# A two-layer graph network on one core: last stage by single tiles, and stores, loads and clears moved between the stages

## The edit

- The last stage goes through single tiles in slots: in one slot the engines work on tiles 0 to 4 places apart. Output rows are stored by tile, the copies of the type rows are gone, and the factors' ring has four slots instead of two.
- The end rows of layer 1 have 15 slots, stored by five in one DMA; those of layer 0 stay at four, stored one at a time.
- The typed output of layer 0 no longer waits for the table's last stores; GpSimd waits for them in the regroup stage, and there clears the sums, which VectorE did at the start of layer 1's edges.
- The zeros of the joint table are stored from slot 3 of the typed output instead of in the regroup stage.
- Both merges' keys are loaded at the start of their edge stage. In the merge, the group matrix is built after the scans and the target rows after the scaling. GpSimd sends 18 words in layer 0's merge instead of 14.

```diff
...
+        self.table_stored = [own(f"table_stored{u}") for u in range(2)]
+        self.joint_zeroed = own("joint_zeroed")
+    def wait_table(self, eng):
+        for u in range(2):
+            eng.wait_ge(self.table_stored[u], 32 * ((NT + 1 - u) // 2))
     def send_words(self, nc, count):
...
-            for r in ROWS:
-                sp.dma_start(g.joint[0:N, :].rearrange("(t p) w -> p t w", p=P)[r],
-                             zero[r, :].unsqueeze(1).to_broadcast([r.stop - r.start, NT, SUMW])).then_inc(zeroed, 16)
...
-            sp.wait_ge(zeroed, 32)
+            sp.wait_ge(acc_zero, 1)
         @block.gpsimd
         def _(pool):
@@ -651,6 +653,8 @@
                 nc.gpsimd.indirect_dma_start(
                     out=word[:, b, :], out_offset=None, in_=g.words[:, :],
                     in_offset=bass.IndirectOffsetOnAxis(ap=g.rowi[:, b:b + 1], axis=0)).then_inc(words_loaded[b], 16)
+            g.wait_table(pool)
+            nc.gpsimd.memset(flat(g.acc_ends[:, :, :]), 0.0).then_inc(acc_zero, 1)
         @block.tensor
...
@@ -1114,7 +1117,8 @@
 HOTA = 3
 METAR = 4
 METAR1 = 6
-ENDR = 4
+ENDS_GROUP = (1, 5)
+ENDS_SLOTS = (4, 3)
 SUMS = 3
...
         MW = 2 * EW if layer == 0 else EW
         ring = METAR if layer == 0 else METAR1
+        per, slots = ENDS_GROUP[layer], ENDS_SLOTS[layer]
+        ENDR = per * slots
         scale = DK ** -0.5 if layer == 0 else 1.0
         kv = sb("kv", [128, KVRING, 2, KVW], FP)
...
             load_flags(0)
+            mk.load(sp, g)
             for k in range(SLOTS_ALL):
...
@@ -1258,11 +1265,13 @@
                     sp.dma_start(g.stat[1, b], total[:, b % 2, 0:EW:EW - 1], allow_slow_non_contiguous=True) \
                         .then_inc(stat_stored[b % 2], 16)
                 j = at_slot(k, END)
-                if j is not None:
+                if j is not None and j % per == per - 1:
+                    u = (j // per) % slots
                     sp.wait_ge(ends_ready, j + 1)
-                    sp.dma_start(g.sums[j], ends[P:P + 2, j % ENDR, :]).then_inc(ends_stored[j % ENDR], 16)
-            for u in range(ENDR):
-                sp.wait_ge(ends_stored[u], 16 * (STEPS // ENDR))
+                    sp.dma_start(g.sums[j - per + 1:j + 1].rearrange("k e w -> e k w"),
+                                 ends[P:P + 2, u * per:(u + 1) * per, :]).then_inc(ends_stored[u], 16)
+            for u in range(slots):
+                sp.wait_ge(ends_stored[u], 16 * ((STEPS // per + slots - 1 - u) // slots))
             for u in range(2):
                 sp.wait_ge(stat_stored[u], 32 * (NB // 2))
@@ -1288,8 +1297,8 @@
                 j = at_slot(k, END)
                 if j is not None:
                     act.wait_ge(sum_ready, j + 1)
-                    if j >= ENDR:
-                        act.wait_ge(ends_stored[j % ENDR], 16 * (j // ENDR))
+                    if j >= ENDR and j % per == 0:
+                        act.wait_ge(ends_stored[(j // per) % slots], 16 * (j // ENDR))
                     nc.scalar.copy(ends[96:PE_ROWS, j % ENDR, :], psA[j % SUMS][96:PE_ROWS, 0:SUMW]).then_inc(ends_ready, 1)
...
@@ -1370,8 +1379,8 @@
         @block.vector
         def _(dve):
             t = Tally(dve, dve_own)
-            t.done(nc.vector.memset(flat(g.acc_ends[:, :, :]), 0.0))
             if layer == 0:
+                t.done(nc.vector.memset(flat(g.acc_ends[:, :, :]), 0.0))
                 t.done(nc.vector.memset(kv[:, :, :, 2 * D:2 * D + 1], 1.0))
...
@@ -1532,7 +1541,29 @@
                 in_chain(k, 3, weights)
-def merge_phase(nc, g, layer, table, load_ahead):
+class MergeKeys:
+    def __init__(self, ctx, nc, layer):
+        sb = lambda name, shape, dt: sbuf(ctx, nc, f"k{layer}_" + name, shape, dt)
...
+    def load(self, sp, g):
+        if self.layer == 1:
+            sp.dma_start(self.key4[:, :], g.keys[1].partition_broadcast(H)).then_inc(self.loaded, 16)
+        sp.dma_start(self.keyr[:, :], g.keys[0].partition_broadcast(EP)).then_inc(self.loaded, 16)
+        for a, cols in enumerate((self.keyc, self.linkc)[0:1 + self.layer]):
+            for n in range(2):
+                sp.dma_start(cols[:, n, :], g.keys[a][1 - n:1 - n + ENDS].rearrange("(c p) -> p c", p=EP),
+                             allow_slow_non_contiguous=True).then_inc(self.loaded, 16)
...
@@ -1583,12 +1610,6 @@
         @block.sync
         def _(sp):
...
             for n in range(2):
                 sp.dma_start(stat[:, n, :].rearrange("h (b w) -> h b w", b=NB),
                              g.stat[n].rearrange("b (h k) e -> h b (k e)", h=H)).then_inc(stat_loaded, 16)
@@ -1601,7 +1622,7 @@
             nc.gpsimd.iota(dump[:, :], pattern=[[EP, EC]], base=(2 - layer) * N, channel_multiplier=1,
                            allow_small_or_imprecise_dtypes=True).then_inc(dump_ready, 1)
             if layer == 0:
-                g.send_words(nc, 14)
+                g.send_words(nc, 18)
...
@@ -1638,29 +1659,12 @@
         @block.vector
         def _(dve):
             t = Tally(dve, dve_own)
-            dve.wait_ge(keys_loaded, 64 + 32 * layer)
+            dve.wait_ge(mk.loaded, 48 * (1 + layer))
             t.done(nc.vector.memset(link[:, :], 0.0))
...
-            t.done(nc.vector.tensor_tensor(lead[:, :], keyr[:, 1:1 + ENDS], keyr[:, 0:ENDS], ALU.not_equal))
...
-            ins.then_inc(group_ready, 1)
...
-            dve.sem_inc(to_ready, 1)
             dve.wait_ge(stat_loaded, 32)
...
@@ -1672,6 +1676,12 @@
             t.done(nc.vector.tensor_tensor_scan(fwd[:, :], link[:, 0:ENDS], part[:, :], 0.0, ALU.mult, ALU.add))
             t.done(nc.vector.tensor_tensor_scan(total[:, ::-1], link[:, ENDS:0:-1], fwd[:, ::-1], 0.0, ALU.mult, ALU.max))
             dve.sem_inc(total_ready, 1)
+            t.done(nc.vector.tensor_tensor(lead[:, :], keyr[:, 1:1 + ENDS], keyr[:, 0:ENDS], ALU.not_equal))
+            t.done(nc.vector.scalar_tensor_tensor(lead[:, :], keyr[:, 1:1 + ENDS], 9.0, lead[:, :], ALU.add, ALU.mult))
+            t.done(nc.vector.tensor_scalar(lead[:, :], lead[:, :], -9.0, None, ALU.add))
+            for c in range(EC):
+                ins = nc.vector.tensor_scalar(group[:, c, :], lead[:, :], keyc[:, 0, c:c + 1], None, ALU.is_equal)
+            ins.then_inc(group_ready, 1)
             dve.wait_ge(cols_ready, 1)
             c2 = coef[:, :, :].rearrange("p c h -> p (c h)")
             t.done(nc.vector.reciprocal(c2, psC[0:EP, EC * H:2 * EC * H]))
@@ -1684,6 +1694,17 @@
                 x = rows[:, c, 0:D].rearrange("p (h e) -> p h e", h=H)
                 ins = nc.vector.tensor_tensor(x, x, coef[:, c, :].unsqueeze(2).to_broadcast([EP, H, DK]), ALU.mult)
             ins.then_inc(scaled, 1)
+            t.done(nc.vector.tensor_tensor(leadc[:, :], keyc[:, 0, :], keyc[:, 1, :], ALU.not_equal))
...
+            dve.sem_inc(to_ready, 1)
 class Types:
@@ -1884,7 +1905,9 @@
         rel_in_psum = sem("rel_in_psum")
         rel_by_dve = sem("rel_by_dve")
         rel_by_act = sem("rel_by_act")
-        stored = [sem(f"stored{u}") for u in range(2)]
+        stored = g.table_stored
+        zero = sb("zero", [P, SUMW], FP)
+        zero_ready = sem("zero_ready")
         block = ctx.enter_context(nc.Block())
         v0t = g.kv0[0:N, :].rearrange("(t p) d -> p t d", p=P)
         table = g.kv1.rearrange("(t p r) d -> p t (r d)", p=P, r=NR)
@@ -1929,6 +1952,12 @@
             load_group(1)
             for s in range(NT + LATE + 1):
+                if s == 3:
+                    sp.wait_ge(zero_ready, 1)
+                    for r in ROWS:
+                        sp.dma_start(g.joint[0:N, :].rearrange("(t p) w -> p t w", p=P)[r],
+                                     zero[r, :].unsqueeze(1).to_broadcast([r.stop - r.start, NT, SUMW])) \
+                            .then_inc(g.joint_zeroed, 16)
                 if s == LATE:
                     sp.wait_ge(bias_ready, 1)
                     ty.store_rows(sp, g, types_saved)
@@ -1957,8 +1986,7 @@
             sp.wait_ge(x1_stored, 32 * NIT)
             for u in range(NU):
                 sp.wait_ge(h_stored[u], 32 * NIT)
-            for u in range(2):
-                sp.wait_ge(stored[u], 32 * ((NT + 1 - u) // 2))
+            sp.wait_ge(g.joint_zeroed, 32)
...
@@ -1966,6 +1994,7 @@
         @block.gpsimd
         def _(pool):
+            nc.gpsimd.memset(zero[:, :], 0.0).then_inc(zero_ready, 1)
...
-            for i in range(NIT):
-                sp.wait_ge(result_ready, i * NU + NU)
+            for a in range(NT):
+                sp.wait_ge(result_ready, a + 1)
                 for r in ROWS:
-                    sp.dma_start(outt[r, bass.ds(i * NU, NU), :], z[r, :, :]).then_inc(stored, 16)
-            sp.wait_ge(stored, 32 * NIT)
+                    sp.dma_start(outt[r, a:a + 1, :], z[r, a % NU:a % NU + 1, :]).then_inc(stored[a % NU], 16)
+            for u in range(NU):
+                sp.wait_ge(stored[u], 32 * NIT)
...
-            def turn(i, number):
-
-                for u in range(NU):
```

(237 more changed lines are left out.)

191 lines of the change are left out of this document (47 added, 144 removed).

## The computation

```python
def _L1_gnn_ref(x, ...):                      # the second layer; the first is alike, with 64 relations on the keys
    k, q, v = (typed_linear(x, W, b).reshape(n, h, dk) for W, b in ((Wk, bk), (Wq, bq), (Wv, bv)))
    k_rel = jnp.einsum('nhd,rhde->rnhe', k, rel_att)
    v_rel = jnp.einsum('nhd,rhde->rnhe', v, rel_msg)
    att = (q[edge_dst] * k_rel[edge_type, edge_src]).sum(-1) * rel_pri[edge_type] / jnp.sqrt(jnp.float32(dk))
    seg = edge_dst * r + edge_type
    ex = jnp.exp(att - amax[seg])
    w = ex / denom[seg]
    hsum = jax.ops.segment_sum(w[:, :, None] * v_rel[edge_type, edge_src], seg, num_segments=S)
    t = (hsum.reshape(n, r, out_dim) * present[..., None]).sum(1) / nrel[:, None]
    trans = typed_linear(t, Wa, ba)
    alpha = jax.nn.sigmoid(skip)[node_type][:, None]
    out = trans * alpha + x * (1.0 - alpha)
    normed = (out - mu) * jax.lax.rsqrt(var + LN_EPS) * ln_g[node_type] + ln_b[node_type]
    return jnp.where(has_msg, normed, x)

h = relu(layernorm(x)); x = x + _L0_gnn_ref(h, ...)
h = relu(layernorm(x)); x = x + _L1_gnn_ref(h, ...)
```

## The kernel as it stood

| what | value |
|---|---|
| time, median of three runs | 2255.96 us (2254.72 to 2263.26) |
| profiled execution | 2263.4 us, span 2261.6 us |
| TensorE matmul busy | 1614.8 us, 71% of the span |
| VectorE busy | 1725.6 us, 76% |
| ScalarE busy | 1240.1 us, 55% |
| GpSimd busy | 1394.6 us, 62% |
| mean granted clock of TensorE | 0.885 of full speed |

### One profiled run, no edit

One profiled execution on the slowest core, in us unless ns is written; L12 is line 12 of the kernel. 1 busy time (PEld: TensorE's weight loads), 2 busy tenths in 40 slices (PEclk: granted clock), 3 DMA queues, 4 the chain that ended last, 5 costly groups with the idle time before them and its releaser, 6 DMA issues. The chain is left out here.

```text
span 2261.6 us, 34499 instructions
## 1 busy us (share of the span) xinstructions
PE 1614.8 (71%) x7665; PEld 1007.8 (45%) x7665; DVE 1725.6 (76%) x3844; ACT 1240.1 (55%) x4389; POOL 1394.6 (62%) x1476
## 2 busy tenths in 40 slices
PE   0575777778777777289999993477777767774576
PEld 0343555555555555144444441254554544442454
DVE  4887999999999999465454433688888978886475
ACT  0231577778787788023233220188888979884222
POOL 0245777777777771577777673677777767650344
PEclk9996788999999998579999997589889989997788
DMA  4536999999999994625453434798999898984501
GB/s 112 154 109 182 203 221 200 233 214 201 238 208 209 225 215 76 165 61 151 139 153 89 130 112 141 196 239 233 216 204 198 221 215 231 206 174 97 124 23 35
DMA packets 195150, 381.94 MB, mean 169 GB/s; under 512 B 54749, under 2 KB 112750, under 8 KB 191578
## 3 DMA queue, kind: packets, MB, share of 16 engines
q0 software_dynamic: 83936, 233.00, 45.1%
q1 hardware_dynamic: 107096, 142.90, 24.3%
q10 hardware_dynamic: 3924, 3.84, 0.8%
HBM read 311.73 MB, written 68.67 MB: 168 GB/s over the span
## 5 line engine op out<-in xcount | busy, mean ns | idle before, releaser
L1212 POOL DMA_INDIRECT g_kv<-kv,idx x880 | 872.9, 992 | 359.9 <-issue 241.9
L1274 ACT ACTIVATE g_kv<-g_kv,g_W 128x64 f32<-128x64 f32 x3408 | 864.5, 334 | 111.6 <-DVE g_W L1499 101.8
L1366 PE MATMUL g_psA<-g_kv,g_hota 128*127 128x257 f32 x1760 | 516.5, 420 | 89.5 <-ACT g_kv L1274 41.4
L1325 PE MATMUL g_psQ<-Qs,g_hot 125*128 x2640 | 421.3, 300 | 145.0 <-DVE g_kv L1421 109.9
L145 POOL DMA_INDIRECT moved<-word_cols,to_cols x392 | 391.0, 998 | 140.2 <-issue 132.7
L1366 PEld LDWEIGHTS g_psA<-g_kv,g_hota 128*127 128x127 f32 x1760 | 326.9, 207 | 169.1 <-DVE g_hota L1438 91.1
L1325 PEld LDWEIGHTS g_psQ<-Qs,g_hot 125*128 125x128 bf16 x2640 | 248.9, 104 | 274.3 <-issue 212.5
L1421 DVE TENSOR_TENSOR g_kv<-g_kv,g_psQ 128x512 f32<-128x512 f32 x440 | 298.6, 679 | 33.7 <-DMA g_kv<-kv,idx 30.8
L1426 DVE TENSOR_REDUCE g_S<-g_kv 128x8 f32<-128x512 f32 x440 | 298.5, 678 | 1.1
L1447 DVE TENSOR_TENSOR acc<-acc,g_psA 127x257 f32 x440 | 182.3, 414 | 74.9 <-ACT g_ends L1293 64.0
L2027 PE MATMUL t_psM<-n_W,t_hm 128*125 128x384 f32 x600 | 235.0, 516 | 0.0
(11 more groups left out here) (341 smaller groups left out, 1742.3 us busy)
## 6 DMA issues: line engine op xcount, KB each, us to landing
g_meta<-meta SPq DMA_DIRECT2D x330, 128.0 KB
kv<-acc SPq DMA_DIRECT2D x13, 1344.0 KB
kv<-Qs SPq DMA_DIRECT2D x12, 1344.0 KB
g_kv<-kv,idx POOLq DMA_INDIRECT x880
sums<-g_ends SPq DMA_DIRECT2D x440, 2.0 KB
moved<-word_cols,to_cols POOLq DMA_INDIRECT x392
kv<-p_qkv SPq DMA_DIRECT2D x25, 224.0 KB
joint<-y_zero SPq DMA_DIRECT2D x1, 2810.9 KB
```

The lines of the kernel that those rows point to most:

```text
L1212: nc.gpsimd.indirect_dma_start(out=kv[:, j % KVRING, f, 0:2 * D], out_offset=None, in_=table[0:rows_in, :], in_offset=bass.IndirectOffsetO ...
L1274: ins = nc.scalar.activation(rows, rows, ACT.Copy, scale=W[:, (j // G) % 2, f, h, j % G:j % G + 1])
L1325: ins = nc.tensor.matmul(psQ[j % 2][:, f * D:(f + 1) * D], hot[0:P, (j // 2) % HOTP, j % 2, f * 128:f * 128 + 128], Q2[:, bass.ds(t * (3 * ...
L1366: ins = nc.tensor.matmul(psA[j % SUMS][0:PE_ROWS, 0:SUMW], hota[:, j % HOTA, f, :], kv[:, j % KVRING, f, D:D + SUMW], start=(f == 0), stop ...
```

## Forecast, written ahead of the run

The prediction took VectorE to bound the last stage and GpSimd's nearly saturated issue to limit layer 1's edges. Last stage 30, seam 9, merges 11 and ring 18 sum to 68 us less: 2188 us, range 2155 to 2222.

## Timing with the edit

The kernel now needs 3.2% less time.

The changed kernel took 2186.45 us (median of three runs, 2182.82 to 2187.66) against 2255.96 before: ratio 0.968, 95% interval 0.9643 to 0.9716, so 69.5 us less. The profiled executions had spans of 2261.6 and 2184.4 us, 77.2 apart.

| stretch | before, us | after, us | difference |
|---|---|---|---|
| all up to the merge of layer 0 | 906.7 | 906.1 | -0.6 |
| merge of layer 0 | 39.5 | 37.1 | -2.4 |
| typed output of layer 0, with the wait at its end | 443.2 | 439.1 | -4.1 |
| regroup | 29.0 | 29.0 | 0.0 |
| edges of layer 1 | 646.8 | 622.7 | -24.1 |

The account below looks back on a forecast made before the run.

Parts of the forecast that it names:

- The last stage: Last stage by single tiles instead of groups of five: 3.9 us a tile instead of 5.4, some 30 us less.
- The drain: End of the last stage, behind the 25 tiles: about 11 us instead of 18, within the 30 us.
- Which engine sets the pace: Last stage by single tiles: both engines run at once, bounded by VectorE, at 3.9 us a tile with its short waits.
- The predicted way to the other side: VectorE and GpSimd slow each other to 6 us a tile, zeros' stores delay layer 0's output: 2265 us; slower 0.02.
- The ring of end rows: Layer 1's edges: fifteen slots remove ScalarE's 34.6 us wait for end-row stores; 18 us of it gained, GpSimd's issue nearly saturated.
- The merges: Keys loaded ahead and key-only work behind the scans: 7 us less in layer 1's merge, 4 in layer 0's.
- The seam before the regroup: Between the layers VectorE idles 12.82 us for the table's stores; the regroup starts under them: 9 us less.
- The clear of the sums: Start of layer 1's edges: moving the clear frees VectorE, but gathers set the pace there: 0 to 4 us.

## Review

### Why the prediction was right

It said 2188 us; 2186.45 were measured. The largest term and its mechanism held, and the errors of the other terms nearly cancelled.

- **The last stage was the largest part, and it is the main cause of the outcome.** Predicted: groups of five, in which TensorE and VectorE take turns at 5.4 us a tile, become single tiles at 3.9 us, with a drain (the time behind the last transform) of 11 us instead of 18: some 30 us less. Measured: the stage went from 154.2 to 116.0 us, 38.2 less, and with the new last stage alone in the old kernel the time fell from 2259.5 to 2216.6 us. The mechanism was right; the 30 us do not follow from its terms. As they are written, they make 25 x 1.5 + 7 = 44.5 us. But 5.4 us holds for a group in the middle only: from the first transform to the last the 25 tiles took 117.1 us, 4.7 a tile, and with that the terms make 26.6 us. Measured are 92.9 us, 3.7 a tile, so 24.2 less. The drain was furthest off: it fell from 22.6 to 10.3 us, for results go out tile by tile, where the last group before had first waited 3.63 us for the store of the group ahead and then scaled five tiles in a row. The start of the stage gave 1.6 us more.
- **Which engine sets the pace.** VectorE was named, at 3.9 us a tile, and that held by little. In the middle of the new stage it is busy 55.9 of 57.1 us and never waits for TensorE, and a tile takes 3.7 us on the mean, since it reads the counts of the next tiles on top of the 3.46 us of most tiles. TensorE's floor lies close under it: its transposes, factors and transform of a tile are 0.22 + 0.35 + 0.11 + 2.79 = 3.47 us at a granted clock of 1.00. With one of VectorE's operations left out the stage fell by 3.8 us only, VectorE was busy 80% instead of 94%, and TensorE set the pace at 3.46 us. The predicted way to the other side, that VectorE and GpSimd slow each other to 6 us a tile, is there in small: the last operation of a tile takes 0.86 us beside GpSimd's scaling and 0.48 without it.
- **The ring of end rows.** Predicted: 15 slots remove ScalarE's waits for stores (34.6 us), of which 18 us count, as the gathers are nearly the limit. Between four slots and fifteen, both with every step stored alone, the edge stage differs by 17.5 us and the kernel by 19.6. The prediction had no working for its 18 us, so that it came this close is in part luck. That the depth does it, not the number of stores, was not in the prediction: fifteen slots stored one at a time took 2184.7 us, as fast as stores by five. The profiles of before and after differ by 24.1 us in that stage. The rest, some 7 us, stays open: with four slots and the rest of the change the stage took 635.8 us, where the old stage took 646.8 and 644.4 us in two kernels, and no run isolates a cause. It need not be the change: the stage of the changed kernel itself took 622.7, 612.4 and 614.2 us in three profiled kernels that do not differ in it, the last two on another chip than the runs on the ring.
- **The merges.** Predicted 7 us in layer 1 and 4 in layer 0, measured 7.7 and 2.4: keys loaded ahead, and the key-only work behind the scans. In layer 0 the scan starts 9.6 us earlier, but GpSimd is sending its 18 words and the first scatter goes out 2.2 us earlier only (931.1 us against 933.3), as forecast.
- **The seam before the regroup, 9 us predicted, about 4 measured.** VectorE's idle time there did fall by 9.2 us, and the key loads landed 1.8 us later, as forecast. VectorE's later wait of 4.7 us for words in the regroup went as well, which was not foreseen. Two things that were not in the sum either took most of this back (9.2 + 4.7 - 1.8 - 4.8 - 3.0 = 4.3 us). The zeros of the joint table are stored from the first instants of the typed output, as the queue that issues them waits for nothing in its first slots, and hold up the value loads there: 4.8 us. The prediction named this delay as a way to a slower kernel, but priced it at nothing. Stored four slots later, the zeros delay the first products no more, and the stage took 3.7 us less than that of a kernel on the same chip with the early zeros. And the clear on GpSimd holds a VectorE operation in the regroup for 3.40 us instead of 0.43, the 3.0 us; with the clear back on VectorE the regroup fell from 29.0 to 26.1 us and the kernel took 2179.4 us, against 2184.7 on the same chip for the changed kernel with its end rows stored one step at a time.
- **The clear of the sums, 0 to 4 us predicted.** Taking it off VectorE freed 5.5 us at the start of the edges that nobody used, as the gathers set the pace there; the stage took 622.7 us without it and 621.4 with it, a smaller difference than that between executions of one and the same stage. That part of the reasoning was right as far as these runs show; the price in the regroup was missed.

The stretches of the two profiled executions add up to 77.1 us, 7.6 more than the 69.5 between the medians; the profiled execution of the kernel before was itself 7.4 us slower than its median, so a single stretch can be off by some us. With the ring's 17.5 us in place of the 24.1 they add up to 70.5. The total came out right partly because a low term (the last stage, 30 us for 38.2) and a high one (the seam, 9 us for 4) made up for each other.

### What to carry to other kernels

When two engines take turns by groups, each stands still in part of the other's turn (4.7 us a tile here); with every engine a tile or two behind the one before it, the stage comes down to about the work of the busier one (3.7 us), and the drain shrinks from a group to a tile (22.6 to 10.3 us). Once the two are that close, cutting the work of one gains little: the other's floor is next. The depth of a store ring has to cover the longest time that a store takes to land among the other transfers: some 14 us here, where four slots covered about 10. A transfer or a clear moved to an "idle" engine or time is not free if it holds up what runs beside it: the zeros delayed ten loads by 8 us, the clear one operation by 3. Look at what runs there, and try it a few slots later.

### What the runs showed of the hardware

GpSimd's clear of 128 x 6550 floats took 5.56 us, as fast as VectorE's (5.52), and a VectorE operation that began 2.44 us into it ended only 0.28 us after it. The Trainium skill, "SBUF — State Buffer", section "Who interferes with whom", says that VectorE in a 2-port mode and GpSimd hold one pair of ports exclusively, for a whole instruction, and that tensor_scalar can enter such a mode; this case's trace agrees (3.40 us beside the clear, 0.43 without).

In the last stage the final VectorE operation of a tile, with two inputs from SBUF, took 0.86 us beside GpSimd's scaling and 0.48 for the very last tile, when GpSimd had finished. The same section says that an operation with two SBUF inputs contends with a GpSimd operation that reads SBUF; the trace agrees, and so does the run without the residual, where the operation starts just ahead of the scaling and takes 0.45 us in most tiles; but no run here takes GpSimd's scaling away.

Issuing a DMA did not cost the same each time: ScalarE took 4.38 us before the change, and 4.33 with the zeros stored later, to issue ten value loads, and 12.39 when 2.8 MB of zeros were stored beside them. Its compute work waits behind that: it began 7.3, 7.6 and 12.4 us behind the start of the stage.
